# A fused decoder layer: v projected right behind q and k, denominators inverted on GpSimd, masks over two banks, context factor in the decay copy

**Trace summary.** One profiled execution on the slowest core, in us unless ns is written; L12 is line 12 of the kernel. 1 busy time (PEld: TensorE's weight loads), 2 busy tenths in 40 slices (PEclk: granted clock), 3 DMA queues, 4 the chain that ended last, 5 costly groups with the idle time before them and its releaser, 6 DMA issues.

```text
span 345.6 us, 7220 instructions
## 1 busy us (share of the span) xinstructions
PE 277.8 (80%) x2287; PEld 215.7 (62%) x2287; DVE 260.3 (75%) x734; ACT 199.3 (58%) x526; POOL 167.5 (48%) x246
## 2 busy tenths in 40 slices
PE   1567999999999999999977521137999999999992
PEld 1233667666666666677655311013599999999992
DVE  2567889999999999999876527775367887788761
ACT  2222557666676666666654235550397779877960
POOL 4222666766666676676554210002418555755243
PEclk9878999999999999999999655555999999999998
DMA  7998100111110012121011010000147778877422
GB/s 234 291 334 304 28 14 20 39 54 55 54 54 19 35 54 56 54 56 44 15 38 29 14 42 0 1 0 8 48 149 183 250 207 246 217 226 219 94 27 27
DMA packets 23447, 33.17 MB, mean 96 GB/s; under 512 B 2440, under 2 KB 18572, under 8 KB 23308
## 3 DMA queue, kind: packets, MB, share of 16 engines
q1 hardware_dynamic: 20572, 29.08, 26.9%
q0 software_dynamic: 2848, 3.75, 6.3%
HBM read 27.26 MB, written 5.56 MB: 95 GB/s over the span
## 4 chain that ended last, share of the span: by engine, by line
PE 74%; DVE 14%; issue 4%; ACT 3%; POOL 2%; DMA 1%; POOLq 1%; DVEq 0%; ACTq 0%
PE mm L686 10%; PE mm L738 6%; PE mm L722 5%; PE tp L618 5%; PE mm L820 4%; PE sc L806 4%; PE sc L808 4%; PE sc L807 4%; PE mm L822 4%; PE mm L821 4%; PE sc L697 4%; PE mm L715 3%; PE sc L666 3%; DVE hits L1051 3%; PE mm L744 3%
## 5 line engine op out<-in xcount | busy, mean ns | idle before, releaser
L483 POOL DMA_INDIRECT out<-yo,idx x16 | 33.2, 2077 | 41.0 <-DVE yo L1142 38.9
L469 POOL DMA_INDIRECT xg<-rows,idx x16 | 19.8, 1236 | 47.0 <-DVE idx L1113 39.0
L423 POOL TENSOR_SCALAR spread<-mv 112x1 f32<-112x1 f32 x48 | 14.4, 299 | 53.9 <-DVE mv L914 52.4
L820 PE MATMUL mm<-w_hi,h_hi 128*112 128x256 f32 x128 | 36.6, 286 | 0.0
L822 PE MATMUL mm<-w_hi,h_lo 128*112 128x256 f32 x128 | 35.8, 280 | 0.0
L821 PE MATMUL mm<-w_lo,h_hi 128*112 128x256 f32 x128 | 35.8, 280 | 0.0
L686 PE MATMUL mm<-wqkv,xnT 128*112 128x512 f32 x64 | 35.3, 680 | 0.4 <-ACT xnT L508 0.4
L806 PE MATMUL sc<-x_hi,w_hi 128*128 128x224 f32 x128 | 35.2, 275 | 0.5 <-DVE x_lo L1121 0.5
L1005 DVE TENSOR_TENSOR sm<-sc,tab 112x448 f32<-112x448 f32 x64 | 35.3, 614 | 0.0
L808 PE MATMUL sc<-x_hi,w_lo 128*128 128x224 f32 x128 | 35.2, 275 | 0.0
L807 PE MATMUL sc<-x_lo,w_hi 128*128 128x224 f32 x128 | 35.1, 274 | 0.0
(11 more groups left out here) (190 smaller groups left out, 802.4 us busy)
## 6 DMA issues: line engine op xcount, KB each, us to landing
w1s<-w SPq DMA_DIRECT2D x8, 1024.0 KB, 6.8
w2s<-w SPq DMA_DIRECT2D x8, 1024.0 KB, 5.7
cx<-ctx_patches SPq DMA_DIRECT2D x16, 224.0 KB, 2.9
rows<-xr SPq DMA_DIRECT2D x16, 115.5 KB, 1.9
out<-xs SPq DMA_DIRECT2D x16, 112.0 KB, 2.4
xs<-x SPq DMA_DIRECT2D x3, 448.0 KB, 7.1
b2r<-b SPq DMA_DIRECT2D x1, 896.0 KB, 10.2
wqkv<-wqkvT SPq DMA_DIRECT2D x1, 768.0 KB, 4.8
```

Of the source, the lines that this page charges most:

```text
L483: pool.indirect_dma_start(out_rows, bass.IndirectOffsetOnAxis(ap=idx[:, h, e:e + 1], axis=0), yo[:, e % EU, h, :], None, compute_op=ALU.ad ...
L820: pe.matmul(got, h_hi[:, c, t], w2_hi[:, s, c, :], start=(c == 0), stop=False)
```

**Starting point.**

- median of 3 runs: 349.12 us (348.07 to 350.38)
- profiled execution: 347.45 us, span 345.6 us
- busy, whole span: PE 277.8 us (80%), DVE 260.3 (75%), ACT 199.3 (58%), POOL 167.5 (48%)
- busy, 100 to 120 us (two slots nearly): PE 18.93 of 20 us, DVE 18.66, POOL 13.72, ACT 12.84; PE clock 1.00
- start of L686 in two slots in a row (chain): 101.27 and 111.57 us: a slot of 10.30 us
- mean times on VectorE, 60 to 160 us: mask L1005 613 ns (448 columns), rotation L992 681 ns (512 columns), L995 and L996 412 and 413 ns (256 columns), division of q L964 392 ns, maximum L951 175 ns, reciprocal L958 235 ns

**Computes.**

```python
# attention, per head (16 heads of 16), after layer norm
q, k = phi(rope(x @ Wq.T)), phi(rope(x @ Wk.T))       # phi = elu + 1
v = x @ Wv.T
step: K_sum += k_t;  KV += k_t v_t^T
      den = max(q_t . K_sum, 1e-6);  y_t = (q_t @ KV) / den
x = x + y @ Wo.T
# context, after layer norm
h = rmsnorm(x_n, g_res) @ W_in + b_in
h_patch = rmsnorm(ctx, g_init)[..., :256]
s_p = decay * s_(p-1) + gain * h_patch_p              # scan over patches
x = x + s[plug] + h                                   # plug: patch of each position
# experts: softmax router, top tokens of each expert, gelu MLP, scatter-add
```

**Change tried.** On TensorE the projection of v moves from behind the scores and the two turns to right behind that of q and k, and the scores move behind the turns. On ScalarE the copies of v move ahead of those of the turned x1 and x2. The maximum and the inversion of the denominators move from VectorE to GpSimd (a power of -1), behind the power of x1; the division of q moves behind the hits, right ahead of the rotation. The four masks of 448 columns become two of 896, with another layout of `sm`; the two half instructions of the rotation's sine part become one. GpSimd no longer multiplies the context by its RMS factor: ScalarE applies it as the scale of the copy of the decay matrix. The slots' bodies become named functions, called in the order shown.

```diff
-        sm = sb("sm", [T, 2, H, T])
+        sm = sb("sm", [T, 2, 4, 4, T])
...
-        sc = [pb(f"sc{i}", [128, 512]) for i in range(4)]
+        sc_all = pb("sc_all", [128, 4 * 512])
+        sc = [sc_all[:, i * 512:(i + 1) * 512] for i in range(4)]
...
+        def raw(half):
+            return sc_all[0:T, half * 1024:(half + 1) * 1024].rearrange("s (q n) -> s q n", q=2)[:, :, 0:4 * T].rearrange("s q (h t) -> s q h t", t=T)
+
+        def masked(j, half):
+            return sm[:, j % 2, 2 * half:2 * half + 2]
...
+                if has(k + 1):
+                    pool.wait_ge(den_ready, k + 2)
+                    pool.sem_inc(pool_passed, 1)
+                    pool.tensor_scalar(den1[:], den[:], EPS_DEN, None, ALU.max).then_inc(den1_ready, 1)
+                    pool.wait_ge(den1_ready, k + 2)
+                    pool.tensor_tensor(rden[:], den1[:], const("minus_one")[0:T].to_broadcast([T, H]), ALU.pow).then_inc(rden_ready, 1)
...
-                    pool.wait_ge(cxr_ready, k + 1)
-                    pool.sem_inc(pool_passed, 1)
-                    pool.tensor_scalar(hp[0:T, j, :], cx[:, j, 0:D], cxr[:, j:j + 1], None, ALU.mult).then_inc(cxn_ready, 1)
-                    pool.wait_ge(cxn_ready, k + 1)
-                    pool.tensor_tensor(hp[0:T, j, :], hp[0:T, j, :], ginit[:], ALU.mult).then_inc(hp_ready, 1)
+                    pool.tensor_tensor(hp[0:T, j, :], cx[:, j, 0:D], ginit[:], ALU.mult).then_inc(hp_ready, 1)
...
-                    act.activation(dep[0:T, (j + 1) % 2, :], tp[1][0:T, 0:T], ACT.Copy).then_inc(dep_ready, 1)
+                    act.wait_ge(cxr_ready, k)
+                    act.activation(dep[0:T, (j + 1) % 2, :], tp[1][0:T, 0:T], ACT.Copy, scale=cxr[:, (j + 3) % STEP:(j + 3) % STEP + 1]).then_inc(dep_ready, 1)
...
+            def slot(k, j):
+                turn_qk(k, j)
+                key_sum(k, j)
+                turn_x(k, j)
+                if has(k - 1):
+                    output_proj(k - 1, j + 1)
+                decay_rows(k, j)
+                patch_marks(k, j)
+                project_qk(k, j)
+                project_v(k, j)
+                turn_x1(k, j)
+                turn_x2(k, j)
+                scores(k, j)
+                context_in(k, j)
+                router(k, j)
+                values(k, j, 0)
+                values(k, j, 1)
+                context_rows(k, j)
...
+            def rotate(k, j):
+                if has(k + 2):
+                    p = j % 2
+                    dve.wait_ge(qk_full, k + 3)
+                    src = mm[0][0:T, 0:2 * D]
+                    dve.tensor_tensor(rot_a[:, p].rearrange("t (h d) -> t h d", d=DH), src.rearrange("t (h d) -> t h d", d=DH), cos, ALU.mult)
+                    halves = src.rearrange("t (h i d) -> t h i d", i=2, d=DH // 2)
+                    turned = rot_b[:, p].rearrange("t (h i d) -> t h i d", i=2, d=DH // 2)
+                    dve.tensor_tensor(turned, halves[:, :, ::-1, :], sin, ALU.mult).then_inc(rope_done, 1)
...
+            def mask_scores(k, j, halves):
+                if has(k):
+                    for half in halves:
+                        dve.wait_ge(sc_full, k * 4 + 2 * half + 2)
+                        dve.tensor_tensor(masked(j, half), raw(half), mask, ALU.mult).then_inc(sm_ready, 1)
...
+            def slot(k, j):
+                add_x2(k, j)
+                key_product(k, j)
+                aggr_x2(k, j)
+                denominator(k, j)
+                if has(k - 1):
+                    add_x1(k - 1, j + 3)
+                if has(k - 1):
+                    stats_x1(k - 1, j + 3)
+                if has(k - 1):
+                    bn_aggr(1, k - 1, (j + 3) % STEP)
+                stats_x(k, j)
+                norm_x1(k, j)
...
                 if has(k + 1) and not (isinstance(k, int) and k == -1):
                     hits_of(k + 1, (j + 1) % STEP)
...
+                divide_q(k, j)
+                rotate(k, j)
...
+                mask_scores(k, j, (0, 1))
+                logits(k, j)
+                count_ends(k, j)
+                exponent_map(k, j)
+                plugs(k, j)
+                softmax_scale(k, j)
```

More of the change, by code:

```diff
@@ L73, in constants @@
         "minus_half": np.full((128, 1), -0.5),
+        "minus_one": np.full((128, 1), -1.0),
         "t_plus_1": (t + 1)[:, None],
@@ L346, in decoder_layer @@
         steps = const("steps").rearrange("p (r c) -> p r c", c=CAND)
[L349 to L355, removed]
+        mask = causal.rearrange("s (q h t) -> s q h t", q=1, h=1).to_broadcast([T, 2, 4, T])
+        def raw(half):
+            return sc_all[0:T, half * 1024:(half + 1) * 1024].rearrange("s (q n) -> s q n", q=2)[:, :, 0:4 * T].rearrange("s q (h t) -> s q h t", t=T)
+        def masked(j, half):
+            return sm[:, j % 2, 2 * half:2 * half + 2]
         @block.sync
@@ L521, in slot @@
                     act.activation(cxsq[:, j, :], cx[:, j, :], ACT.Square, accum_out=cxss[:, j:j + 1]).then_inc(cxss_ready, 1)
[L522 to L527, removed]
                 if has(k + 2):
@@ L534, in slot @@
                                        mm[1][0:T, 0:D].rearrange("t (a e d) -> t a e d", e=2, d=DH)[:, :, e, :], ACT.Copy).then_inc(v_ready, 1)
+                if has(k - 1):
+                    act.wait_ge(t2_full, k)
+                    act.activation(x1nT[:, (j + 1) % 2].rearrange("p k t -> p (k t)"), tp[0][:, 0:KD * T], ACT.Copy).then_inc(x1nT_ready, 1)
+                if has(k - 2):
+                    act.wait_ge(t3_full, k - 1)
+                    act.activation(x2nT[:, p].rearrange("p k t -> p (k t)"), tp[1][:, 0:KD * T], ACT.Copy).then_inc(x2nT_ready, 1)
                 if has(k + 3) and not (isinstance(k, int) and k == SLOT0):
@@ L635, in sum_lengths, with turn_qk @@
                 last.then_inc(len_summed, 1)
-            def slot(k, j):
-                p = j % 2
+            def turn_qk(k, j):
                 if has(k):
@@ L645, in slot, with key_sum, turn_x @@
                     need(pe, dep_ready, k - 1)
-                    flip(tp[1], qn[:, p], KD)
-                    flip(tp[1][:, KD * T:], phi[:, p, D:2 * D], KD).then_inc(tqk_full, 1)
+                    flip(tp[1], qn[:, j % 2], KD)
+                    flip(tp[1][:, KD * T:], phi[:, j % 2, D:2 * D], KD).then_inc(tqk_full, 1)
+            def key_sum(k, j):
                 if has(k + 1):
                     need(pe, phi_ready, k + 2)
-                    need(pe, sm_ready, k * 4)
+                    need(pe, sm_ready, k * 2)
                     pe.matmul(sc[0][0:T, 0:D], causal, phi[:, (j + 1) % 2, D:2 * D], start=True, stop=True).then_inc(ksum_full, 1)
+            def turn_x(k, j):
                 if has(k + 2):
@@ L658, in slot, with output_proj, decay_rows @@
                     sum_lengths()
-                if has(k - 1):
[L660 to L667, removed]
+            def output_proj(b, j):
+                if isinstance(b, int) and b == 0:
+                    pe.wait_ge(ld_w, 16 * W_LOADS)
+                    pe.wait_ge(win_ready, 1)
+                need(pe, yT_ready, b + 1)
+                need(pe, sm_ready, (b + 1) * 2)
+                for c in range(KD):
+                    last = pe.matmul(sc[2][0:T, 0:D], yT[:, j % 2, c, :], wo[:, c, :], start=(c == 0), stop=(c == KD - 1))
+                last.then_inc(wo_full, 1)
+            def decay_rows(k, j):
+                if has(k - 1):
                     need(pe, plug_ready, k)
@@ L671, in slot, with patch_marks @@
                     pe.matmul(tp[1][0:T, 0:T], const("depool"), plug[:, (j + 1) % 2, :], start=True, stop=True).then_inc(dep_full, 1)
+            def patch_marks(k, j):
                 if has(k):
@@ L678, in slot, with project_qk @@
                     last.then_inc(ends_full, 1)
+            def project_qk(k, j):
                 if has(k + 2):
@@ L685, in slot, with scores @@
                     for c in range(KD):
-                        last = pe.matmul(mm[0][0:T, 0:2 * D], xnT[:, p, c, :], wqkv[:, c, 0:2 * D], start=(c == 0), stop=(c == KD - 1))
+                        last = pe.matmul(mm[0][0:T, 0:2 * D], xnT[:, j % 2, c, :], wqkv[:, c, 0:2 * D], start=(c == 0), stop=(c == KD - 1))
                     last.then_inc(qk_full, 1)
+            def scores(k, j):
                 if has(k):
                     need(pe, kT_ready, k + 1)
-                    need(pe, sm_ready, k * 4)
+                    need(pe, sm_ready, k * 2)
                     need(pe, logit_read, k - 2 + HEAD if not isinstance(k, int) or k >= 2 else 0)
@@ L696, in slot, with turn_x1 @@
                             own = slice(32 * q, 32 * q + 32)
-                            last = pe.matmul(sc[q][0:T, c * 2 * T:(c + 1) * 2 * T], kT[own, p, c, :],
-                                             qpad[own, p, c].rearrange("p e t -> p (e t)"), start=True, stop=True)
+                            last = pe.matmul(sc[q][0:T, c * 2 * T:(c + 1) * 2 * T], kT[own, j % 2, c, :],
```

(134 more changed lines are left out.)

**Outcome.** Run time went up by 23.4%.

The changed kernel takes 429.45 us (428.28 to 433.61, 10 runs) where the kernel before takes 348.63 us beside it: a ratio of 1.234, 95% interval 1.228 to 1.240. That is 81 us slower; the forecast was 355 us, 6 us slower. The ratio is that of the fast runs, which leave out the one of 433.61 us.

A forecast was written before the change was run, and what follows sets the result against it. VectorE's ring was to set the slot: rotation 0.66 us later, 0.26 given back by shorter rotation and masks, stated sum +0.45 us in about 13 slots, +6 us, giving 355 us, range 346.5 to 360.5.

The forecast's parts named there:

- the hole in TensorE behind the projection of v: Attention slot, context projection's wait for the copy of v: 0.57 us each in 13 slots, to close with v moved ahead.
- VectorE's ring: Attention slot: VectorE's round from x1's sum through rotation, masks and phi to x1 sets the new slot; TensorE alone allows 9.7 us.
- the division of q waiting for GpSimd ahead of the rotation: VectorE: the division (0.39 us) waits for the inverse at about 104.5, ends near 104.9; rotation starts 0.66 us later.
- GpSimd's maximum and power: GpSimd, queued behind x1's power: the pair costs 1.29 us, with the inverse at about 104.5.
- TensorE's clock at full: TensorE in the attention slots: the prediction has no term for a lower clock and gives no size.
- 0.45 us a slot: Attention stage: the summed growth of each slot, in about 13 slots, +6 us.
- 0.66 less 0.26: VectorE in a slot: rotation starts 0.66 us later; shorter rotation and masks give back 0.26.
- the 0.24 us: VectorE: x1's aggregate comes some 0.24 us earlier, with the maximum and reciprocal (0.18 + 0.23 us) taken off.
- The other way out: Inverse lands under the hits, VectorE's ring stays below TensorE's, 13 holes of 0.5 us vanish: 342.5 us; faster by over 1% 0.17.

**Why the prediction was wrong.**

**The main cause.** The change moves the inversion of 16 denominators per token from VectorE's reciprocal (0.235 us) to a power of -1 on GpSimd, which takes 3.005 us and lies on the path that sets the slot: VectorE stands still for 2.83 us until it is done, and TensorE for 3.26 us behind VectorE's mask. That move, with the division of q put behind the hits, gave 430.6 us (one run) when it was made alone in the kernel before; the whole change with the inversion back on VectorE took 355.7 us, where the kernel before took 349.1 us. Of the time added to a slot nearly half is the power's length, and nearly half the lower clock on which TensorE works after the wait.

**Where the slot's time went.** Eight slots of the changed kernel, from the power that starts at 61.26 us to the one at 187.72, take 15.81 us each on the mean; before, a slot took 10.30 us. The runs divide the 5.5 us:

| what is still there | time, us | slot, us | step in the slot, us |
|---|---|---|---|
| kernel before | 349.1 | 10.30 | |
| all but the inversion on GpSimd | 355.7 | 10.45 | 0.15 the rest of the change |
| and GpSimd's maximum and a power over one column | 363.7 | 11.00 | 0.55 these two and the hand-over |
| and the power over all 16 columns, clock kept up by unused matmuls in the hole (one run) | 402.4 | 13.36 | 2.36 the other 15 columns |
| the change as it is | 429.5 | 15.81 | 2.45 TensorE's lower clock |

The step of the columns is the power's own growth: 3.005 us for 16 columns less 0.646 us for one is 2.36 us. Nothing hides any of it. From the first inversion to the last, 15 slots, the traces take 154.8, 158.6, 168.9, 201.0 and 232.8 us in the order of the table, so that the last two steps are 32.1 and 31.8 us. By the measured times the last step is 27.1 us, as the part behind the last inversion is 3.4 us longer in the trace with the clock kept up.

**Step by step.**

- The prediction had the hole in TensorE behind the projection of v (0.57 us a slot) close. It did; the context projection no longer waits for the copy of v. That gave nothing, since TensorE no longer sets the slot.
- It had VectorE's ring (its instructions and waits from one slot to the next) set the new slot, with the division of q waiting for GpSimd ahead of the rotation. That is what happened.
- It priced GpSimd's maximum and power at 1.29 us, from a scalar operation and a power of the first normalisation of x that stood next to each other in the trace. This is the term that failed. Those work on one column; the denominators have 16. From the end of x1's power to the end of the inverse the changed kernel took 3.66 us (108.18 to 111.84). With the power on one column the same stretch took the 1.29 us that were priced (99.05 to 100.34). The row of the old trace said 112x1, the diff said `[T, H]`, and the price was carried over without its size.
- It left TensorE's clock at full. With a slot of 10.75 us that would have held: with the power on one column, TensorE waits 0.8 to 1.5 us a slot for the mask and the clock stays 1.00 from 40 to 180 us. With 16 columns it waits 3.26 us and then runs at a mean clock of 0.52 from 114.55 to 121.70 us; of its two levels, 1.2 and 2.4 GHz, that is almost wholly the lower one. Bridging the hole in each slot with 20 unused matmuls kept 1.00 and took the whole from 429.5 to 402.4 us. The Trainium skill, page "TensorE: Matmul & The Clock Gate", section "HAM oscillation — how this bites in real kernels", describes a kernel whose every burst of matmuls starts on the lower clock because a wait stands between the bursts. The trace agrees in the main, with VectorE's mask as what is waited for: in eight slots in a row the values behind the wait took 2.22 to 2.47 us, where they took 1.47 us with the clock kept up.
- Even for a power of one column the forecast was short: it had 0.45 us a slot (its terms, 0.66 less 0.26, add to 0.40) and 355 us; that kernel has 0.70 us a slot (11.00 less 10.30) and took 363.7 us. Here the term that failed is the 0.24 us by which the aggregate of x1's statistics was to come earlier, with the maximum and the reciprocal off VectorE. The aggregate starts 1.15 us after x1's sum with them in between (111.36 to 112.51, before) and 1.15 us without them (107.66 to 108.81, one column), so taking them away saved VectorE nothing there. With the 0.24 us the 0.45 us become 0.69 of the measured 0.70 us.
- The other way out, in which the inverse lands under the hits and the time is 342.5 us, is also refuted for the rest of the change: with the inversion on VectorE no instruction waits for it, the hole behind v is closed, and the slot is still 10.45 us, and TensorE still waits 0.29 and 0.34 us for VectorE's mask in two slots of the trace: VectorE's ring is still the longer one.

In the prediction's terms the slot's growth is 0.45 us as forecast, 0.24 us that VectorE did not save, 2.37 us by which the pair on GpSimd was priced too low (3.66 less 1.29) and 2.45 us for the lower clock: 5.51 us, as measured (15.81 less 10.30).

**What stays open.** The rest of the change costs 6.5 us (355.7 against 349.1; 3.4 to 8.0 us by the interval of the ratio). In the traces the eight middle slots are 1.2 us longer together, and the second and third inversion come 2.0 us later after the first. The stretch from the last reciprocal of the denominators to the turn of the router's probabilities grew from 31.5 to 37.9 us, at a mean clock of about 0.79 before and 0.68 after. Not all of that need be the change: the kernel with the one-column power has the same rest of the change and goes from the last division of q to that turn in 32.2 us at a clock of 0.73, where the one with the inversion on VectorE takes 35.6 us at 0.66. Which part does it was not tried.

**What to carry to other kernels.**

A duration read from a trace belongs to a shape: before an operation is moved to another engine, price it by columns there, and if the trace has it only at one column, treat what each more column costs as the open term of the forecast. An instruction taken off an engine saves its time only if the engine has no wait at that place anyway. When a moved instruction sits between two engines' rings, its length can be charged twice: once as the wait, and again as the lower clock that TensorE runs on when it comes out of the hole. A hole closed on one engine gives nothing if another engine's ring (its instructions and waits, round to the next slot) is as long.

**What the runs showed of the hardware.**

- A power on GpSimd costs 0.646 us for one column of 112 partitions and 3.005 us for 16, a mean of 0.157 us for each further column ((3.005 - 0.646) / 15); no size between was run. GpSimd's add of 512 columns in the changed kernel's trace takes 1.268 us, 2.5 ns a column. The Trainium skill, page "GPSIMD Engine Reference", section 3.1, states 4,497 ns for an add of 2,048 columns, 2.2 ns each: the add here lies near it. Section 4.1 of that page of the Trainium skill advises VectorE for an elementwise add, multiply or maximum, with GpSimd about 2 times slower for two inputs. The power is none of the three, and against the reciprocal it is 3.005 to 0.235 us here, nearly 13 times; for this operation the measurement decides.
- A hole of 3.26 us in TensorE was followed by matmuls at the lower clock (0.52 from 114.55 to 121.70 us), until about the next projection of q and k, which took 1.93 us as in the run with the clock kept up. Holes of 0.8 to 1.5 us, one in each slot, left the clock at 1.00.
- From the start of x1's sum to the start of the aggregate of its statistics VectorE took 1.15 us, with a maximum and a reciprocal of 16 columns in between or without them.
- Two masks of 896 columns over two PSUM banks take 2.08 us where four of 448 took 2.21 us.
